# Mixture stage's attention: scores and maxima two steps ahead in three PSUM banks, ScalarE's output copy one step later

**Profiler page.** One profiled execution on the slowest core, in us unless ns is written; L12 is line 12 of the kernel. 1 busy time (PEld: TensorE's weight loads), 2 busy tenths in 40 slices (PEclk: granted clock), 3 DMA queues, 4 the chain that ended last, 5 costly groups with the idle time before them and its releaser, 6 DMA issues. The chain is left out here.

```text
span 3394.4 us, 46857 instructions
## 1 busy us (share of the span) xinstructions
PE 2989.6 (88%) x16388; PEld 2258.7 (67%) x16388; DVE 1996.2 (59%) x5348; ACT 1550.9 (46%) x3598; POOL 1019.8 (30%) x1143
## 2 busy tenths in 40 slices
PE   6999799997999968978788757998689999989999
PEld 5777678885666735446466646775367777768887
DVE  5666687775565554333747767664588777752121
ACT  5777566564666651134222244444455555531100
POOL 3656332222444430000156730000133233322222
PEclk9999899998999977988899878999799999999999
DMA  2000301101000030203100020003000000020000
GB/s 87 2 2 2 116 31 33 32 32 59 2 1 1 1 126 4 99 7 119 62 4 4 2 101 1 1 1 126 26 1 1 1 1 1 1 103 13 13 13 13
DMA packets 65872, 105.51 MB, mean 31 GB/s; under 512 B 9315, under 2 KB 29795, under 8 KB 65509
## 3 DMA queue, kind: packets, MB, share of 16 engines
q1 hardware_dynamic: 65222, 102.41, 8.6%
q0 software_dynamic: 416, 0.10, 0.0%
HBM read 89.75 MB, written 12.85 MB: 30 GB/s over the span
## 5 line engine op out<-in xcount | busy, mean ns | idle before, releaser
L661 POOL TENSOR_SCALAR a_P<-a_P,a_rec 128x512 f32<-128x512 f32 (+3 forms) x256 | 301.3, 1189 | 343.7 <-DVE a_rec L816 343.5
L402 ACT ACTIVATE tree_value<-tree_bit,table_lut,tree_step 128x256 f32<-128x256 uint8 x496 | 275.5, 595 | 136.1 <-DVE tree_value L416 71.4
L416 DVE COPY_PREDICATED tree_value<-tree_bit,tree_value 128x256 f32<-128x256 uint8 x434 | 233.6, 545 | 132.9 <-ACT tree_value L402 104.5
L732 ACT ACTIVATE a_P<-a_P,a_low 128x384 f32<-128x384 f32 (+3 forms) x512 | 281.7, 558 | 22.4 <-DVE a_low L810 22.3
L101 PE MATMUL bank<-f_xT_hi,f_w_hi 128*128 128x512 f32 (+1 forms) x704 | 276.0, 392 | 8.1 <-DVE f_w_lo L1153 8.1
L102 PE MATMUL bank<-f_xT_hi,f_w_lo 128*128 128x512 f32 (+1 forms) x704 | 275.5, 391 | 0.0
L103 PE MATMUL bank<-f_xT_lo,f_w_hi 128*128 128x512 f32 (+1 forms) x704 | 275.4, 391 | 0.0
L810 DVE CUSTOM_DVE_ANT_0 a_P<-bank,a_causal 128x384 f32<-128x384 f32 (+3 forms) x512 | 223.1, 482 | 59.5 <-PE bank L889 59.0
L1077 POOL CAST f_h_hi<-f_sg 128x512 fp32r<-128x512 f32 (+1 forms) x88 | 86.5, 983 | 546.3 <-DVE f_sg L1174 275.5
L739 ACT ACTIVATE a_PT<-bank 128x512 f32<-128x512 f32 x320 | 173.7, 594 | 80.6 <-PE bank L900 80.0
L1176 DVE TENSOR_TENSOR f_sg<-bank,f_sg 128x512 f32<-128x512 f32 (+1 forms) x44 | 30.4, 691 | 270.7 <-PE bank L103 270.7
(11 more groups left out here) (452 smaller groups left out, 7927.1 us busy)
## 6 DMA issues: line engine op xcount, KB each, us to landing
f_w_raw<-in_f_w SPq DMA_DIRECT2D x11, 768.0 KB, 12.6
f_w_raw<-table_w SPq DMA_DIRECT2D x11, 768.0 KB, 11.2
tree_idx<-in_f_idx SPq DMA_DIRECT2D x62, 128.0 KB, 2.1
table_w<-tree_value SPq DMA_DIRECT2D x62, 128.0 KB, 1.7
x_res<-in_x SPq DMA_DIRECT2D x4, 1024.0 KB, 10.9
m_piece<-in_m_wq SPq DMA_DIRECT2D x2, 2048.0 KB, 12.1
m_piece<-in_m_wo SPq DMA_DIRECT2D x2, 2048.0 KB, 8.7
m_piece<-in_m_w_gate SPq DMA_DIRECT2D x2, 2048.0 KB, 10.6
```

What stands on the lines that cost most here:

```text
L402: act.activation(prog.tree_value[(h + to) % 4][:, :], prog.tree_bit[h % 2][0][:, :], ACT.Identity, bias=prog.table_lut[:, 2 * k:2 * k + 1] ...
L416: dve.copy_predicated(prog.tree_value[(h + keep) % 4][:, :], prog.tree_bit[h % 2][bit][:, :], prog.tree_value[(h + other) % 4][:, :]).then ...
L661: last = pool.tensor_scalar(Pr[j][:, g, col:col + n], Pr[j][:, g, col:col + n], rec[:, j, i, g:g + 1], None, ALU.mult)
L732: last = act.activation(Pr[j][:, k, col:col + n], Pr[j][:, k, col:col + n], ACT.Exp, bias=low[:, j, i, k:k + 1], scale=-1.0, accum_out=tot ...
```

**Timings so far.**

| | before |
|---|---|
| median of 3 runs | 3400.1 us (3399.96 to 3402.16) |
| profiled execution, its own time | 3396.18 us |
| its span | 3394.4 us |
| mean granted TensorE clock | 0.936 |
| busy PE / DVE / ACT / POOL | 88% / 59% / 46% / 30% |
| PE busy from 1431 to 1496 us, the attention's steps | 39.84 of 65.00 us |
| DVE, ACT busy there | 20.69, 24.07 us |

**Computes.**

```python
att = jnp.einsum('shd,thd->hst', q, kk) / np.sqrt(HEAD_DIM)   # S = 256
causal = jnp.tril(jnp.ones((S, S), bool))
att = jnp.where(causal[None], att, jnp.finfo(att.dtype).min)
att = jax.nn.softmax(att, axis=-1)
attn_out = jnp.einsum('hst,thd->shd', att, v).reshape(S, N_HEADS * HEAD_DIM) @ wo
```

**Modification.** Scores and maxima are issued two steps ahead of the division in place of one. Scores rotate through the banks 0, 1 and 6, and the buffer of maxima has three places. ScalarE's helper is split: in step i it does exponentials(i), weight copy(i-1) and output copy(i-2). TensorE issues scores(i+2), transposes(i), output(i-1); VectorE maxima(i+2), division(i).

```diff
@@ -2834,7 +2834,7 @@
     OT = prog.sb(name + "_OT", [P, HEADS, S], F32)
     bias = prog.sb(name + "_bias", [1, 4096], F32, offset=at_ot)
     x1 = prog.sb(name + "_x1", [P, ST, D], F32)
-    nm = prog.sb(name + "_nm", [P, 2, 4], F32)
+    nm = prog.sb(name + "_nm", [P, 3, 4], F32)
     rs = prog.sb(name + "_rs", [P, 2, 4], F32)
     prog.at = at_ot
     sg = [prog.sb(f"{name}_sg{i}", [P, S], F32) for i in range(2)]
@@ -2855,10 +2855,11 @@
             jobs.append((("R", i - 1), 4 + (i - 1) % 2))
     jobs.append((("R", len(QK) - 1), 4 + (len(QK) - 1) % 2))
     jobs += [(("v",) + k, 6 + i % 2) for i, k in enumerate(VJ)]
-    jobs.append((("S", 0), 0))
+    S_BANK = (0, 1, 6)
+    jobs += [(("S", 0), 0), (("S", 1), 1)]
     for i in range(len(AT)):
-        if i + 1 < len(AT):
-            jobs.append((("S", i + 1), (i + 1) % 2))
+        if i + 2 < len(AT):
+            jobs.append((("S", i + 2), S_BANK[(i + 2) % 3]))
         jobs.append((("PT", i), 2 + i % 2))
         if i:
             jobs.append((("O", i - 1), 4 + (i - 1) % 2))
@@ -2904,13 +2905,16 @@
         def two(ap, nk):
             return ap.rearrange("p (h n) -> p h n", h=2)[:, :, 0:nk]
 
-        def out(act, i):
+        def weights(act, i):
 
             qt, m = AT[i]
-            nk = (qt + 1) * P
             act.wait_ge(*J.full(("PT", i), 0))
             act.activation(PT[i % 2][:, 0:qt + 1, :], ps[J.bank(("PT", i))][:, 0:256 * (qt + 1)].rearrange("p (k n) -> p k n", k=qt + 1),
                            ACT.Copy).then_inc(J.frees(("PT", i)), 1)
+
+        def out(act, i):
+
+            qt, m = AT[i]
             act.wait_ge(*J.full(("O", i), 0))
             act.activation(OT[:, 2 * m:2 * m + 2, qt * P:(qt + 1) * P], ps[J.bank(("O", i))][:, 0:256].rearrange("p (h n) -> p h n", h=2),
                            ACT.Copy).then_inc(J.frees(("O", i)), 1)
@@ -2938,11 +2942,15 @@
                 if i >= 2:
                     act.wait_ge(*J.full(("PT", i - 2), 0))
                 for hh in (0, 1):
-                    last = act.activation(Pr[i % 2][:, hh, 0:nk], ps[i % 2][:, hh * 256:hh * 256 + nk], ACT.Exp,
-                                          bias=nm[:, i % 2, 2 + hh:3 + hh], scale=SC, accum_out=rs[:, i % 2, hh:hh + 1])
+                    last = act.activation(Pr[i % 2][:, hh, 0:nk], ps[J.bank(("S", i))][:, hh * 256:hh * 256 + nk], ACT.Exp,
+                                          bias=nm[:, i % 3, 2 + hh:3 + hh], scale=SC, accum_out=rs[:, i % 2, hh:hh + 1])
                 last.then_inc(J.frees(("S", i)), 1)
                 if i:
-                    out(act, i - 1)
+                    weights(act, i - 1)
+                if i >= 2:
+                    out(act, i - 2)
+            weights(act, len(AT) - 1)
+            out(act, len(AT) - 2)
             out(act, len(AT) - 1)
             act.wait_ge(*prog.table_lut_in(0, 32))
             act.wait_ge(*prog.tree_ready(0, 2))
@@ -2995,13 +3003,14 @@
             def maxima(i):
                 qt, m = AT[i]
                 dve.wait_ge(*J.full(("S", i), 0))
-                link(dve.tensor_reduce(nm[:, i % 2, 0:2], two(ps[i % 2][:, :], (qt + 1) * P), AX.X, ALU.max, negate=True))
-                dve.tensor_scalar(nm[:, i % 2, 2:4], nm[:, i % 2, 0:2], SC, None, ALU.mult).then_inc(c_mx.sem, 1)
+                link(dve.tensor_reduce(nm[:, i % 3, 0:2], two(ps[J.bank(("S", i))][:, :], (qt + 1) * P), AX.X, ALU.max, negate=True))
+                dve.tensor_scalar(nm[:, i % 3, 2:4], nm[:, i % 3, 0:2], SC, None, ALU.mult).then_inc(c_mx.sem, 1)
 
             maxima(0)
+            maxima(1)
             for i, (qt, m) in enumerate(AT):
-                if i + 1 < len(AT):
-                    maxima(i + 1)
+                if i + 2 < len(AT):
+                    maxima(i + 2)
                 dve.wait_ge(*J.read(("S", i), 0))
                 link(dve.reciprocal(rs[:, i % 2, 2:4], rs[:, i % 2, 0:2]))
                 for hh in (0, 1):
@@ -3101,9 +3110,9 @@
                 nk = (qt + 1) * P
                 pe.wait_ge(*J.vacant(("S", i), 0))
                 for hh in (0, 1):
-                    o = ps[i % 2][:, hh * 256:hh * 256 + nk]
+                    o = ps[J.bank(("S", i))][:, hh * 256:hh * 256 + nk]
                     pe.matmul(o, QT[:, 2 * m + hh, qt * P:(qt + 1) * P], KT[:, m, 0:nk], start=True, stop=False, skip_group_check=True)
-                    last = pe.matmul(ps[i % 2][:, hh * 256 + qt * P:hh * 256 + nk], prog.ident_b[:, :], prog.mask_b[:, 1, :],
+                    last = pe.matmul(ps[J.bank(("S", i))][:, hh * 256 + qt * P:hh * 256 + nk], prog.ident_b[:, :], prog.mask_b[:, 1, :],
                                      start=False, stop=True, skip_group_check=True)
                 last.then_inc(J.fills(("S", i)), 1)
 
@@ -3117,9 +3126,10 @@
                 last.then_inc(J.fills(("O", i)), 1)
 
             scores(0)
+            scores(1)
             for i, (qt, m) in enumerate(AT):
-                if i + 1 < len(AT):
-                    scores(i + 1)
+                if i + 2 < len(AT):
+                    scores(i + 2)
                 pe.wait_ge(*c_pr(0, i + 1))
                 pe.wait_ge(*J.vacant(("PT", i), 0))
                 for kt in range(qt + 1):
```

**Outcome.** The edit hardly moved the run time (-0.39%).

| | before | after |
|---|---|---|
| median (executions) | 3399.56 us (6) | 3388.28 us (6) |
| lowest to highest | 3396.26 to 3402.16 | 3385.72 to 3390.21 |
| ratio | | 0.9961 (0.9949 to 0.9973) |
| profiled execution, its span | 3394.4 us | 3386.9 us |
| mean granted TensorE clock | 0.936 | 0.938 |

The account below looks back on a forecast made before the run. Each attention step was taken as bound by a 4.26 us TensorE-VectorE loop, left unchanged. Saving 4.2 us at the end, less 0.6 for filling, plus 0.5 for denser matmuls gave 3400.1 - 4.1 = 3396 us, range 3390 to 3402.

Parts of the forecast that it names:

- the steps' chain: Attention steps, start and end together: 4.2 us saved in the last steps less 0.6 us of filling, net 3.6 us.
- within 0.2% of before: Whole kernel: time changes by no more than 0.2%, chance 0.77; faster by more 0.16, slower by more 0.07.
- the steady loop stays as it is: Steady attention steps: the TensorE-VectorE loop keeps its 4.26 us, since scores and maxima keep their places in program order.
- ScalarE's wait for an output: Steady steps: exponentials no longer wait for the output copy just before, which buys nothing since ScalarE was not last.
- the last two steps take 3.8 us in place of 8.0: Last two attention steps, with no scores left to make: transposes follow in 3.8 us against 8.0, saving 4.2 us.
- filling the pipeline costs 0.6 us: Start of the steps: one more scores and maxima before the first division, at most 0.69 + 0.17 us, say 0.6.
- TensorE's last matmuls may come a bit denser, at a better clock, say 0.5 us more: TensorE's last matmuls: possibly denser and at a better clock, a further gain of 0.5 us.
- The strongest way to slower: Four later steps also falling to half clock: 10 us more less the 4 us gain, giving 3406 us.
- The price of such a step: A later step at half clock: its 2.60 us on TensorE doubles.

**Why the prediction was wrong on the size of the gain, and right on the steps' chain.**

The prediction was 3396 us, range 3390 to 3402, a gain of 4.1 us, with a time within 0.2% of before the likeliest; measured were 3388.28 us, 11.3 us or 0.3% less than before. PT n stands for the transposes of step n (0 to 15), the end for the time from PT 15 to the last output copy.

The main cause: about half of the gain is a shorter chain at the end of the attention steps, and about half is TensorE's granted clock, which no longer falls to 1.2 GHz there and is down for a shorter time in the early steps. In the traces before and after the stretch from the first scores to the end of the output projection is 10.39 us shorter. The chain gives 5.04 of it: 4.25 in the last two steps and 1.14 behind them, less 0.35 at the start. The rest, 5.35, is put down to the clock: 2.01 in the last outputs, 2.00 in the output projection, 1.34 net in the early steps. The first two are what full clock measured there without the change; the third is the difference of two traces.

- That the steady loop stays as it is, because scores still follow the output of the step before on TensorE and maxima still stand ahead of the division on VectorE: right. A steady step took 4.25 us, before 4.26. ScalarE's wait for an output shrank from 2.47 us in a step to 0.27, one of 2.10 us came up before the weight copy in its place, and nothing came of it, as forecast.
- That the last two steps take 3.8 us in place of 8.0: right. They took 3.76 us, 4.25 less. The two halves of the change need each other there: with only the later output copy those two steps took 5.61 us and the kernel 3.3 us less than before by the medians (ratio 0.9987, 0.9975 to 0.9999); with only the earlier scores they took 7.71 us and the kernel did not gain (1.0002, 0.9991 to 1.0012).
- That filling the pipeline costs 0.6 us: it cost 0.35 us. So the steps' chain gave 3.90 us, where the prediction had 3.6.
- Not worked out: the wait behind the last transposes. Before, ScalarE copied output 14 and only then the weights of step 15, and TensorE stood still for 0.96 us between the last two outputs. The split order turns that round. At full clock the piece from the last transposes to the last output copy took 4.03 us in the old order (with the last step filled by unread matmuls) and 2.89 in the new: 1.14 us. The 0.96 us stand in the trace of the kernel before.
- The step that failed: "TensorE's last matmuls may come a bit denser, at a better clock, say 0.5 us more". That term measured 5.15 us in the traces, ten times as much: 1.14 denser, and by the clock 2.01 up to the last output copy and 2.00 in the projection. The 1.34 us of the early steps had no term at all. The trace before showed the half clock: behind the last step's 2.24 us wait the granted clock was 0.52 until past the first projection matmuls, and four output matmuls took 1.91 us in place of 1.03. The prediction read the clock of the early steps only (0.68) and used it only for its case against. The later output copy by itself is enough to remove it: with that alone the end took 2.83 us and the projection 28.17, with the earlier scores alone 6.27 and 30.24.
- The strongest way to slower, four later steps at half clock, did not happen in the kernel itself. Something like it does exist: in kernels that run the V projection, the 16 steps and the output projection 8 times in place of once, PT 0 to 13 took from 51.5 to 58.4 us from pass to pass with the change, 51.8 to 52.9 without it, and there the gain was 3.75 us a pass, less than the 5.04 of the chain. The later output copy alone gained 32.4 us there, the whole change 30.0, so the earlier scores paid only in the kernel that runs the stretch once. The price of such a step was too high: the prediction added 2.60 us to a step at half clock, and measured were 4.02 us in place of 2.79 in an early step and 5.70 in place of 3.82 in a later one, 1.2 to 1.9 us more.

What shows that the clock is a cause of its own: the kernel before, with one more unread set of scores in the last step's wait, had an end and a projection 4.0 us shorter in the trace, at full clock, and no wait of the chain was removed. With those three stages run 8 times, the end was at full clock in 8 of 8 passes with that filling, with the later copy alone and with the whole change, and in 1 of 8 without any of them. What the filling did not bring is a faster kernel: it took 3402.86 us beside 3397.88 (ratio 1.0005, 0.9994 to 1.0016). In its trace the early steps, unchanged, ran 5.4 us longer at a mean clock of 0.67, and what follows the projection another 4.6 us. The Trainium skill, page "TensorE: Matmul & The Clock Gate", section "Part 1: The HAM clock gate", says that activity is watched through a window that runs freely and is not reset when a kernel starts, so that the place of the switch varies from run to run. The passes are in line with that as far as the place goes: one program took 51.52 us for PT 0 to 13 at a clock of 0.80 and 58.43 us at 0.65. No run here shows the window itself.

Open: the medians differ by 11.3 us, and by 12.9 in a second session, the stretch by 10.4; the rest is not explained. The parts around the stretch, which no edit touches, vary by more than that: what follows the projection took from 1868.1 to 1875.3 us in the six traces of kernels that run the stretch once. So the split into chain and clock holds for the traced stretch and not, to the microsecond, for the medians. The shorter early fall goes with the earlier scores: PT 0 to 13 took 49.46 or 49.47 us in the three traces that have them, with the later copy or without, and 50.80, 50.83 and 56.23 us in the three that don't. With the stages run 8 times they did not shorten it, and why is not shown.

**What to carry to other kernels.**

Issuing a producer further ahead buys nothing in the steady state when the consumer's engine still takes it in the same place of its program order; look for the gain, and the loss, in the first and last steps, and follow the chain until the next stage starts. Where the engines wait for one another in each step, read the granted clock in windows over the drain (the last steps, which have nothing more to start) and over the first matmuls of the next stage, and price them at both levels: here a chain that is 5 us shorter made the stretch 10 us shorter. Don't trust a single pass for the clock's part: repeat the stretch within one kernel and take what is the same in every pass as the change's own. Where a change has two halves, time each by itself in that form too: here one half gave all of the gain of the repeated stretch.

**What the runs showed of the hardware.**

- The same wait of TensorE, 2.23 to 2.24 us behind the same work, was followed by half clock in 7 of 8 passes of one execution and by full clock in one; with that wait at 0.93 to 0.94 us it was full clock in 8 of 8, and with unread matmuls that left 1.21 us of it, also in 8 of 8.
- How long the clock stays down, once it has fallen in the early attention steps, varies by several steps with nothing changed in the program: 51.5 to 58.4 us for the same 13 steps, mean clock 0.80 to 0.65.
- A step at half clock is not twice as long. An early step took 4.02 us at a clock of 0.50 and 2.78 us at 1.00, with TensorE busy 2.72 and 1.48 us of it and VectorE 1.14 us in both.
- Executions of the kernel before ranged from 3391.8 to 3408.2 us in one session (29 executions), those of the changed kernel from 3384.8 to 3390.2 us over two sessions (12).
